# Attention by pairs of heads, with two 64-row score matmuls side by side

**Profiler page.** The page is one execution under the profiler, slowest core; times in us unless marked ns, Lnnn a source line. Parts: engine busy times, 40 slices in busy tenths (PEclk is TensorE's granted clock), DMA queues, the critical chain, the costliest instruction groups (busy, mean ns, idle before and its releaser), DMA issues.

```text
span 827.1 us, 12723 instructions; the slowest of 8 cores (824.1 to 827.1 us)
## 1 busy us (share of the span) xinstructions
PE 786.0 (95%) x3695; PEld 348.2 (42%) x3769; DVE 503.5 (61%) x464; ACT 583.9 (71%) x608; POOL 285.5 (35%) x393
## 2 busy tenths in 40 slices
PE   0899999999999999999999999999999999999985
PEld 0455444444444444334444444444444444444442
DVE  3354478887344456447667656666765666666675
ACT  3255000003998999989899988989898998988745
POOL 4153254696520025502233332223422222341233
PEclk9999999999999999999999999999999999999999
DMA  9676677585500000351201020110111011021122
GB/s 198 143 158 133 112 115 180 103 201 115 166 1 2 0 1 2 77 76 39 40 26 40 26 64 27 39 39 27 39 34 58 26 39 39 27 54 34 41 78 102
DMA packets 61269, 56.23 MB, mean 68 GB/s; under 512 B 48002, under 2 KB 50306, under 8 KB 60178
## 3 DMA queue, kind: packets, MB, share of 16 engines
q1 hardware_dynamic: 54240, 40.41, 19.0%
q0 software_dynamic: 5664, 9.08, 7.7%
q10 hardware_dynamic: 1300, 5.93, 2.6%
HBM read 44.53 MB, written 8.39 MB: 64 GB/s over the span
## 4 chain that ended last, share of the span: by engine, by line
PE 88%; DMA 6%; DVE 2%; issue 2%; ACT 2%; POOL 1%; DVEq 0%; POOLq 0%; ACTq 0%
PE psA L699 26%; PE psB L718 25%; PE psB L630 11%; PE psA L630 8%; PE psB L764 5%; PE psB L738 5%; PE psB L540 4%; DMA W<-wvt 4%; DMA W<-wot 2%; PE psB L768 1%; PE psA L647 1%; PE psB L809 1%; ACT xs L1103 1%; PE psB L542 0%; DVE rec L963 0%
## 5 line engine op out<-in xcount | busy, mean ns | idle before, releaser
L1103 ACT ACTIVATE xs<-psA 128x1024 bf16<-128x1024 f32 x512 | 514.8, 1024 | 165.7 <-PE psA L699 152.0
L927 DVE RECIPROCAL rec<-psB 64x512 f32<-64x512 f32 x63 | 211.4, 3355 | 162.8 <-PE psB L718 162.1
L699 PE MATMUL psA<-hr,U 128*128 128x512 bf16 x1009 | 301.0, 379 | 3.9 <-ACT xs L1103 1.8
L718 PE MATMUL psB<-xs,U 128*128 128x512 bf16 x993 | 297.7, 379 | 1.5
L699 PEld LDWEIGHTS psA<-hr,U 128*128 128x128 bf16 x1024 | 92.3, 97 | 139.1 <-issue 48.1
L718 PEld LDWEIGHTS psB<-xs,U 128*128 128x128 bf16 x1024 | 99.7, 97 | 121.4 <-issue 1.7
L333 POOL TENSOR_SCALAR vv<-mv 128x1 f32<-128x1 f32 x60 | 13.5, 226 | 320.7 <-DVE mv L858 320.3
L630 PE MATMUL psB<-W,U 128*128 128x512 bf16 x423 | 97.8, 384 | 1.3 <-DMA W<-wvt 0.8
L630 PE MATMUL psA<-W,U 128*128 128x512 bf16 x328 | 74.1, 379 | 0.4
L738 PE MATMUL psB<-W 128*128 128x512 bf16 x188 | 63.6, 379 | 1.4 <-DMA W<-wot 1.2
L630 PEld LDWEIGHTS psB<-W,U 128*128 128x128 bf16 x432 | 42.2, 99 | 50.9 <-issue 3.0
(11 more groups left out here) (153 smaller groups left out, 596.4 us busy)
## 6 DMA issues: line engine op xcount, KB each, us to landing
xs<-x SPq DMA_DIRECT2D x32, 512.0 KB, 4.9
out<-x1g SPq DMA_DIRECT2D x15, 512.0 KB, 2.7
xs<-wrm ACTq DMA_DIRECT2D x3, 1024.0 KB, 6.9
W<-wvt POOLq DMA_DIRECT2D x2, 1024.0 KB, 25.2
W<-wkpt POOLq DMA_DIRECT2D x1, 2048.0 KB, 27.2
W<-wqpt POOLq DMA_DIRECT2D x1, 2048.0 KB, 20.9
xs<-wim ACTq DMA_DIRECT2D x2, 1024.0 KB, 8.6
hr<-wim SPq DMA_DIRECT2D x2, 1024.0 KB, 5.9
```

What stands on the lines that cost most here:

```text
L699: ins = e.matmul(ps[:, 512 * k:512 * k + 512], U1[:, T * (h // 2) + 128 * kt:T * (h // 2) + 128 * kt + 128], qz[:, QG * (hc % NB):QG * (hc ...
L718: ins = e.matmul(pv, U2[:, o:o + 128], PT[:, 1024 * (i % NB) + 512 * k:1024 * (i % NB) + 512 * k + 512], start=(kt == 0), stop=(kt == NT - 1))
L927: e.reciprocal(rec[o:o + 64, :], pv[l:l + 64, :]).then_inc(v_rc, 1)
L1103: e.activation(slot(PT, i, NB), pss_of(i), AF.Exp, scale=0.125).then_inc(a_exp, 1)
```

**Timings so far.**

| what | value |
|---|---|
| median of 3 runs (lowest, highest) | 827.78 us (827.22, 828.45) |
| profiled execution, its own time | 828.9 us |
| its span (slowest core; all cores) | 827.1 us (824.1 to 827.1) |
| TensorE busy | 786.0 us, 95% |
| ScalarE busy | 583.9 us, 71% |
| VectorE busy | 503.5 us, 61% |
| GpSimd busy | 285.5 us, 35% |
| chain of waits, share of TensorE | 88% |
| mean granted TensorE clock, core 0 | 0.997 |
| first and last exponential start (core 0) | 199.8 and 782.8 us |

**Reference program.**

```python
x = L0_attn_x                                     # (8, 2048, 1024), 16 heads of 64
h = layernorm(x)
q, k, v = rope(h @ Wq.T), rope(h @ Wk.T), h @ Wv.T        # per head
att = softmax(einsum('bhqd,bhkd->bhqk', q, k) * 64 ** -0.5)
x = x + layernorm(einsum('bhqk,bhkd->bhqd', att, v) @ Wo.T)
y = real(ifft(fft(layernorm(x)) @ (w_real + 1j * w_imag)))  # one real 1024x1024 matrix M
x = x + layernorm(y + bias)
```

**Change tried.** A step now takes one tile of 128 keys for both heads of a pair. The two score matmuls contract over 64 rows each, head one on rows 0 to 63 and head two on rows 64 to 127, into two PSUM banks. The zero-padded copies `qz` and their GpSimd copies are gone. Each step leaves the mode of 128 rows once and comes back once. Value matmuls follow a fixed order in runs of one head (`V_RUNS`), and a table (`SEG`, `SEG_M`, `SEG_LAST`) places scores (S), values (V) and other products (B) in each step; there are five buffers of exponentials. The matmuls of M with one output row now have 128 columns of weights. PSUM of the M stage is emptied by VectorE instead of ScalarE. The result of a pair is copied to SBUF by VectorE, GpSimd moves the sums across the halves, and the reciprocal is taken on 128 rows for both heads at once.

```diff
         def scores(i):
-            ps = pss_of(i)
-            for k in range(2):
-                kt = 2 * j + k
-                ins = e.matmul(ps[:, 512 * k:512 * k + 512],
-                               U1[:, T * (h // 2) + 128 * kt:T * (h // 2) + 128 * kt + 128],
-                               qz[:, QG * (hc % NB):QG * (hc % NB) + QG], start=True, stop=True)
+            for r in (0, 64):
+                ins = e.matmul(pss_of(i)[:, 8 * r:8 * r + 512],
+                               U1[r:r + 64, T * p + 128 * kt:T * p + 128 * kt + 128],
+                               U0[r:r + 64, T * p + QG * qg:T * p + QG * qg + QG], start=True, stop=True)
             ins.then_inc(t_sc, 1)
...
+V_RUNS = (("up", 2), ("dn", 4), ("up", 4), ("dn", 4), ("up", 4), ("dn", 3), ("up", 4), ("dn", 5), ("up", 2))
+SEG = ("SB", "BBSBB", "BS", "VVS", "VVVVS", "VVSV", "VSVV", "VS",
+       "VBVSB", "VVSBVB", "SBV", "VVSBV", "VSV", "BBSVB", "BVSVB", "VVVSBVV")
...
+        for i in range(NSTEP):
+            hp, kt = i // NT, i % NT
+            seg = SEG_M[hp][kt] if hp < HP else SEG_LAST[kt] if hp == HP * NQG - 1 else SEG[kt]
+            for token in seg:
+                if token == "S":
+                    if i + 2 < NSTEP:
+                        if seen < i + 1:
+                            e.wait_ge(a_exp, i + 1)
+                            seen = i + 1
+                        scores(i + 2)
+                elif token == "V":
+                    if seen < NT * hp + V_ORDER[k][1] + 1:
+                        seen = NT * hp + V_ORDER[k][1] + 1
+                        e.wait_ge(a_exp, seen)
+                    values(hp, k)
+                    k += 1
+                elif hp < HP:
...
+                        m_slot(unit, piece)
...
+                elif i >= NT * HP + TILE_AT:
+                    tile_slot(hp - HP - (kt < TILE_AT), piece)
+                    piece += 1
...
+        def m_start(u):
+            e.wait_ge(v_m, u) if u else e.wait_ge(v_rs, 2 * NT)
...
-                return lambda kc: Fd_v[i][:, kc:kc + 1]
+                return lambda kc: tabC[:, 4128 + 4 * i + kc:4256 + 4 * i + kc]
...
+        def pv_out(hp):
+            e.wait_ge(t_v, 2 * NT * (hp + 1))
+            if hp >= 1:
+                e.wait_ge(v_ot, hp)
+            e.tensor_copy(pvs[0], pvA)
+            e.tensor_copy(pvs[1], pvB).then_inc(v_pv, 1)
+
+        def reciprocals(hp, c):
+            e.wait_ge(g_sh, 2 * hp + 2)
+            e.reciprocal(rec[:, c:c + 256], rec[:, c:c + 256]).then_inc(v_rc, 1)
...
+        def sums_across(hp):
+            e.wait_ge(v_pv, hp + 1)
+            if hp >= 1:
+                e.wait_ge(v_ot, hp)
+            e.tensor_copy(rec[0:64, :], pvs[0][64:128, :]).then_inc(g_sh, 1)
+            e.tensor_copy(rec[64:128, :], pvs[1][0:64, :]).then_inc(g_sh, 1)
...
+        def last_sums(tc):
+            c = 128 * tc
+            e.copy(rec[0:64, c:c + 128], pvA[64:128, c:c + 128])
+            e.copy(rec[64:128, c:c + 128], pvB[0:64, c:c + 128]).then_inc(a_rc, 1)
```

More of the change, by code:

```diff
@@ new lines, with v_order, m_unit_ends @@
+TILE_AT = 8
+TILE_ORDER = (("o", 0), ("o", 1), ("f", 0), ("o", 2), ("f", 1), ("o", 3), ("f", 2), ("f", 3))
+M_TOKENS = (9,) * 8 + (6, 9) + (9,) * 8 + (6, 10)
+def v_order():
+    nxt, out = {"up": 0, "dn": 0}, []
+    for part, n in V_RUNS:
+        for _ in range(n):
+            out.append((part, nxt[part]))
+            nxt[part] += 1
+    return out
+V_ORDER = v_order()
+V_DONE = [1 + max(k for k, (_, kt) in enumerate(V_ORDER) if kt == t) for t in range(NT)]
+def m_unit_ends():
+    ends, unit, left = {}, 0, M_TOKENS[0]
+    for step in range(NT * HP):
+        for token in SEG_M[step // NT][step % NT]:
+            if token == "B" and unit < len(M_TOKENS):
+                left -= 1
+                if left == 0:
+                    ends.setdefault(step, []).append(unit)
+                    unit += 1
+                    left = M_TOKENS[unit] if unit < len(M_TOKENS) else 0
+    assert unit == len(M_TOKENS)
+    return ends
@@ L60, in mirrored, with bias_rows @@
     return main, dcol, orow
+def bias_rows(b):
+    rows = np.zeros((128, 512), dtype=np.float32)
+    rows[0], rows[64] = b[0:512], b[512:1024]
+    return rows
 def perm_f_of_pos():
@@ L184, in build @@
     psG = [psB[:, 1024:1536], psB[:, 1536:2048]]
[L187 to L194, removed]
+    M_PAIRS = [(2 * u, 2 * u + 1) for u in range(8)] + [None, (17, 18)] + [(2 * u - 1, 2 * u) for u in range(10, 18)] + [None, (36, 37)]
+    NPA, NUNIT = 19, len(M_PAIRS)
     slot = lambda t, i, n: t[:, 1024 * (i % n):1024 * (i % n) + 1024]
@@ L473, in m_edges @@
             e.wait_ge(g_m, 21)
-            e.wait_ge(t_m, NPIECE)
             wload(W1[:], wo_h, d_wo)
[L476 to L504, removed]
+        for i in range(NSTEP):
+            hp, kt = i // NT, i % NT
+            if i == 0:
+                fold(4); fold(5)
+            if hp >= 1 and kt == 1:
+                sums_across(hp - 1)
+            if i in (18, 20):
+                fold((18, 20).index(i) + 6)
+            if i in (72, 83, 98, 108):
+                m_rows((72, 83, 98, 108).index(i))
+            if i == 119:
+                m_edges()
+            if hp > HP and kt == 2:
+                what, tc = TILE_ORDER[(hp - 1) % HP]
+                n = TCQ * ((hp - 1) // HP - 1) + tc
+                if what == "o":
+                    after_oproj(n)
+                else:
+                    after_ffn(n)
+        after_ffn(TCQ * LASTQ - 1)
         n = TCQ * LASTQ
@@ L533, in _ @@
     def _(e):
[L534 to L542, removed]
         def product_column(out, i, b, m, stage):
@@ new lines, in m_start, with m_operands @@
+        def m_start(u):
+            e.wait_ge(v_m, u) if u else e.wait_ge(v_rs, 2 * NT)
+            if u == 0:
+                e.wait_ge(d_p0t, 32)
+                e.wait_ge(d_st, 16)
+            if u < 8 and u % 2 == 0:
+                e.wait_ge(g_fold, 4 + 4 * (u // 2 + 1))
+        def m_operands(k):
+            if k < 16:
+                return k % 4, k // 4, 128, A
+            if k < NPA:
+                return k - 17, 4, 1, A
+            if k < NPA + 16:
+                return (0, 3, 1, 2)[(k - NPA) % 4], (k - NPA) // 4, 128, B
+            return k - NPA - 17, 4, 1, B
@@ new lines, in m_part, with m_has_last, m_columns @@
+        def m_part(k, ps, j, stop):
+            i, b, m, (stat, mov, last_stat, last_mov, col) = m_operands(k)
+            lhs, rhs = (stat(i, b, m)(j), mov(i, j)) if j < 4 else (last_stat(i, b, m), last_mov(i)[:, 0:512])
+            return e.matmul(ps, lhs, rhs, start=(j == 0), stop=stop)
+        def m_has_last(k):
+            i, _, _, stage = m_operands(k)
+            return stage[3](i) is not None
+        def m_columns(u):
+            ps, stage = psG[0], A if u == 8 else B
+            for nb in range(4):
+                product_column(ps[:, nb:nb + 1], 0, nb, 128, stage)
+                product_column(ps[:, 4 + nb:5 + nb], 3, nb, 128, stage)
+            product_column(ps[:, 8:9], 0, 4, 1, stage).then_inc(t_m, 1)
@@ new lines, in m_slot @@
+        def m_slot(u, j):
+            if j == 0:
+                m_start(u)
+            if M_PAIRS[u] is None:
+                if j == 0:
+                    m_columns(u)
+                return
+            (kx, ky), (X, Y) = M_PAIRS[u], psG
+            lx, ly = m_has_last(kx), m_has_last(ky)
+            if j < 4 + lx:
+                ins = m_part(kx, X, j, j == 3 + lx)
+            else:
+                ins = m_part(ky, Y, j - 4 - lx, j == 7 + lx + ly)
+            if j == M_TOKENS[u] - 1:
@@ L678, in _ @@
             proj(ps_of(g), g, W0).then_inc(t_qp, 1)
-        NI = NQG * NH * HS
         def scores(i):
[L683 to L688, removed]
+            hp, kt = i // NT, i % NT
+            p, qg = hp % HP, hp // HP
+            if p == 0 and kt == 0:
+                for k in range(NB):
+                    e.wait_ge(d_rT[k], 16 * (NB + qg + 1))
@@ L702, in scores @@
-            ins.then_inc(t_sc, 1)
-        def values(i):
-            hc, j = i // HS, i % HS
-            h = hc % NH
-            pv = pv_of(hc)
-            if j == 0:
-                if hc >= 2:
-                    e.wait_ge(v_ot, hc - 1)
-                elif hc == 0:
-                    e.wait_ge(a_vev, NT)
-                    e.wait_ge(v_rs, NT + 15)
-            e.wait_ge(a_exp, i + 1)
-            for k in range(2):
-                kt = 2 * j + k
-                o = 1536 * kt + 192 * (h // 2) + 64 * (h % 2)
-                ins = e.matmul(pv, U2[:, o:o + 128], PT[:, 1024 * (i % NB) + 512 * k:1024 * (i % NB) + 512 * k + 512],
-                               start=(kt == 0), stop=(kt == NT - 1))
-            ins.then_inc(t_pv, 1)
@@ L722, in oproj_part, with values @@
-        def oproj_part(n, m):
+            for r in (0, 64):
+                ins = e.matmul(pss_of(i)[:, 8 * r:8 * r + 512],
```

(255 more changed lines are left out.)

204 lines of the change are left out of this document (45 added, 159 removed).

**Effect.** The kernel now needs 1.1% more time.

| what | before | after |
|---|---|---|
| median, us | 828.0 (827.22 to 828.45) | 837.2 (836.57 to 837.37) |
| ratio after to before, 95% interval | | 1.0111 (1.0093 to 1.0128) |
| span of the slowest core, us | 827.1 | 835.8 |
| TensorE, VectorE, ScalarE busy, us | 786.0, 503.5, 583.9 | 782.8, 451.4, 569.0 |
| weight loads busy, us | 348.2 | 268.6 |

The kernel is 9.2 us slower. To find where, the span of the slowest core is cut at the starts of the exponentials, numbered 0 to 511 in both kernels.

What follows compares the result with a forecast made beforehand. The prediction took TensorE as the limit in attention, with ScalarE close behind. It summed 827.8 - 7 (paired score matmuls) - 6 (filled steps) + 2 (tail) to near 817 us, between 798 and 840.

Steps and rivals of the forecast that it cites:

- Two changes of mode cost 0.095 to 0.10 us each: Each attention step: entering and leaving the 64-row mode costs TensorE 0.095 to 0.10 us a change, 0.19 us a step.
- The two matmuls overlap fully: Score matmuls of each attention step: full overlap gives back 0.216 us of TensorE, leaving about 7 us net over 512 steps.
- The way to the slower side that the prediction named: Attention steps: double weight loads after the drain and staggered starts make pair and changes 0.47 us, about 842 us; slower: 0.28.
- The new table of the order: Attention: spreads other products over the 4 of 16 steps that lacked them and waited for ScalarE; 6 us over four groups.
- VectorE's evacuation of the M stage and the copies it takes from ScalarE come out even: First group: ScalarE's lost copies gain a few us; single-buffered M products and evacuating a pair cost about as much.
- The sum needs no term for transfers: Whole kernel: the sum 827.8 - 7 - 6 + 2 holds no amount for waits on loads.
- The tail pays about 2 us: End of the kernel: moving the sums before the reciprocal costs about 2 us.
- the 13 us that the prediction gave attention: Attention: a gain of about 7 us from paired score matmuls and 6 us from filling steps that waited for ScalarE.

**Why the prediction missed: the pair paid, two loads and the tail took more.**

The prediction was 817 us, faster; measured were 837.2 us, slower by 9.2. The main cause is that the new order lays open waits that the kernel before hid, two of them for loads: with the wait for the sine table moved to its first reader and the projection weights loaded earlier and in halves it took 825.4 us, and with the first reciprocal of the tail taken earlier as well 823.4 us, which is faster than before (ratio 0.9936).

1. *Two changes of mode cost 0.095 to 0.10 us each, read from a change of columns in the trace before.* Nearly: 0.096 us in, 0.106 us out of the mode of 64 rows and 0.010 us on the matmul behind, 0.212 us where the prediction had 0.19. In the trace before, the change of columns costs 0.094 us each way, and the same 0.010.
2. *The two matmuls overlap fully, pair and changes cost about 0.41 us, 0.42 with the second weight load.* Nearly: 0.428 us, against 0.431 for two full ones. Counted as TensorE's work the change gives only 3 ns a step, 1.5 us in all, not 7. The way to the slower side that the prediction named (pair and changes at 0.47 us, 842 us; by its own terms that is 843 to 844) did not happen; that the time came near it is luck, as the reason is another.
3. *The new table of the order fills steps that waited for ScalarE and gives 6 us.* Wrong in cause. With the two score matmuls over all 128 rows, one after the other, in the new order (the same columns, weights and banks, other values), the 128 steps 256 to 384 take 143.0 us, as in the kernel before, and exponentials 160 to 511 take 392.9 us against 394.9: the order gave 2.0 us there, not 6. The pairs bring another 7.0 us there (385.9), mostly in steps with only one or two other matmuls. TensorE has caught up with ScalarE in many of these, and both halves of the scores are ready 0.2 us sooner after such a wait; the 7.0 us are measured, this way to them is read from the starts. In the whole kernel the pair is worth 11.0 us: with full-row score matmuls in the new order it took 848.2 us.
4. *VectorE's evacuation of the M stage and the copies it takes from ScalarE come out even.* Not quite: exponentials 32 to 128 take 117.2 us against 116.3, and 119.5 with full-row score matmuls. So the new order and M stage cost 3.2 us there, of which the pairs gave 2.3 back. No run separates order and M stage.
5. *The sum needs no term for transfers.* This is the step that failed. The products of M used to start in step 4 and only their second product waited for the sine table, which landed 1.9 us ahead of it; now the first waits, in step 2, 4.0 us. The load of the projection weights needs the buffer that the M stage reads. Its issue slipped by 10.6 us, from 345.2 to 355.8 us, while its first reader was due only 4.3 us later (367.1 against 362.8 us); that one had waited 0.6 us, and now waits 6.0. The diff shows both: where the wait for the table stands, and how late the last M unit ends. Around each pause the clock was at half, on the slowest core for 6.8 and 10.2 us. Both loads together cost 11.8 us (837.2 less the 825.4 of the kernel with both loads mended). On the slowest core the second was 6.0 us of waiting and 3.0 us of slower clock; with the first taken away the exponentials 0 to 32 took 37.0 to 38.6 us, by core, where they had taken 41.4 to 43.0.
6. *The tail pays about 2 us.* Too small: 4.3 us (48.6 us after the last exponential starts, 44.3 before). Not only are the sums moved first; the last product tile now ends with the last step, and VectorE's work on it, which stands ahead of the first reciprocal as before, starts 2.7 us after the last exponential's start and not 1.3 us ahead of it. The first reciprocal starts 6.8 us after it, against 2.9. Taking that reciprocal ahead of the tile's residual was worth 2.0 us.

In sum: of the 13 us that the prediction gave attention, 7.9 are there once the waits for the loads are gone (on the slowest cores 575.1 us from the first exponential to the last, against 583.0), and the slower tail leaves 4.6 of the whole. A gain of this size can't bear a transfer that lands this close to its reader (1.9 us ahead, 0.6 us behind), and the prediction read no row on the transfers.

**What to carry to other kernels.**

When a change moves the order of work on the limiting engine, look up each transfer it waits for: when its buffer comes free, when it lands, and how far away its first reader is; a load that landed 2 us ahead of its reader or less became a wait here. Two 64-row matmuls side by side of 512 columns, fenced by two changes of mode, cost TensorE what two full ones cost (0.428 and 0.431 us). They paid where the engine behind waits for both results; if two pairs could share the changes they should pay on TensorE too: an estimate from these figures is 0.64 us for 0.86, which no run here shows. And put a wait in front of the first instruction that reads the data, not in front of the stage.

**What the runs showed of the hardware.**

- A change from 128x128 to 64x128 cost 0.096 us, the change back 0.106 us, and the matmul behind 0.010 us more, with the pair itself put at the 0.216 us of one matmul. The change of columns in the trace before (128x128 to 128x1) cost 0.094 us each way and the same 0.010.
- Two 64-row matmuls on different rows and PSUM banks start 3 ns apart; the next full matmul started 0.322 us after the first of them, where behind two full ones it starts after 0.431.
- TensorE paused for 2.5 to 4.0 us for the table and for 3.8 to 6.0 us for the weights, by core. During each pause or within 1.1 us of its end the clock fell to half, for 3.4 to 6.8 us and for 3.4 to 10.2 us. The projection's pause and the slow stretch behind it lost 9.0 us on the slowest core.
- Shorter pauses can do it too. With the table's pause taken away, five of eight cores still had 3.4 us at half clock, behind pauses of 1.1 and 0.5 us; with both loads mended one of eight had, and with the tail mended too two, though the pauses are the same. Behind a pause of 2.6 us in the tail it was six of eight. Why some cores and not others stays open.
